# A windowed and an axial attention on one core: the second axis token-major, scores in 32-row tiles, other orders

## The edit

For the second axis, k and v come out of one token-major projection (tokens on the partitions, 512 columns per matmul), so the block turn, the spread of k and the masking of v go; ScalarE reads PSUM twice (high part, and a float32 copy), GpSimd takes the difference, and eight DMAs lay v out by sequence. The gram of that axis is made of four concurrent 32-column tiles. The scores use four 32-row tiles and k masked twofold instead of two 64-row tiles and fourfold. Norm and group-mean matmuls are cut into four diagonal 32x32 tiles. The scatter of the window's v goes from VectorE to ScalarE, and its bias is folded into the output bias at the start. Banks and the orders of all engines are new; TensorE's pipeline goes from five to seven steps.

```diff
-        k_four = sb("k_four", [P, 2, G, NW, 4, N], F16)
+        k_two = sb("k_two", [P, 2, G, NW, 2, N], F16)
...
-        QK_BANK, NORM_BANK, V_BANK, DEN_BANK, PV_BANK, Z_BANK = 0, 4, 5, 1, 3, 7
-        S_BANK, KV_BANK, Q_BANK = (6, 0), (3, 3), (5, 2)
+        QK_BANK, NORM_BANK, V_BANK, DEN_BANK, PV_BANK, Z_BANK = 3, 5, 5, 5, 7, 7
+        S_BANK, KV_BANK, Q_BANK = (0, 5), (5, 0), (3, 4)
...
+            def spread_v_rows(img):
+                reach(sp, kv_lo[1], img)
+                for s in range(8):
+                    rows = slice(SEQ * s, SEQ * s + SEQ)
+                    sp.dma_start(v_wide[1][rows, s].rearrange("p l t n -> p (l t) n"),
+                                 kv[1][rows, :, :, D:2 * D].rearrange("p l t n -> p (l t) n")).then_inc(v_spread, 16)
...
             def window_norms(img):
                 for t in range(2):
-                    last = pe.matmul(ps[:, NORM_BANK + t, :], head16[:], qk_sq[:, t, :], start=True, stop=True)
+                    for q in range(4):
+                        rows = slice(32 * q, 32 * q + 32)
+                        last = pe.matmul(ps[rows, NORM_BANK + t, :], head16[rows, rows], qk_sq[rows, t, :],
+                                         start=True, stop=True)
...
-            def scores(g, img):
+            def scores(img):
...
                         for n, (kp, qp) in enumerate(PASSES):
-                            for t in range(2):
-                                rows = slice(64 * t, 64 * t + 64)
-                                at = q * TOK + w * N
-                                last = pe.matmul(ps[:, S_BANK[g] + t, at:at + N],
-                                                 k_four[rows, kp, g, w, 2 * q:2 * q + 2].rearrange("p h n -> p (h n)"),
+                            for q in range(4):
+                                rows = slice(32 * q, 32 * q + 32)
+                                last = pe.matmul(ps[:, S_BANK[q // 2] + q % 2, at:at + N],
+                                                 k_two[rows, kp, g, w].rearrange("p h n -> p (h n)"),
                                                  qk[rows, 0, qp, g, cols], start=(n == 0), stop=(n == 2))
...
             def axial_kv(a, img):
+                    for t in range(2):
+                        n = 0
+                        for c in range(2):
+                            for wp, xp in PASSES:
+                                last = pe.matmul(ps[:, KV_BANK[a] + t, :], xn[1][:, xp, c * TOK + t * P:c * TOK + t * P + P],
+                                                 w_l1[a]["kv"][:, wp, c, :], start=(n == 0), stop=(n == 5))
...
             def gram_matmuls(a, img):
+                            for n, (kp, vp) in enumerate(PASSES):
+                                for q in range(4):
+                                    own = slice(g * P + 32 * q, g * P + 32 * q + 32)
+                                    dst = ps[32 * q:32 * q + 32, G_BANK[a] + g, t * TOK:(t + 1) * TOK]
+                                    last = pe.matmul(dst.rearrange("p (s e) -> p s e", e=32), kv[1][:, kp, t, own],
+                                                     v_wide[1][:, :, vp, t, own], start=(n == 0), stop=(n == 2))
...
             def group_means(layer, img):
                 for h in range(2):
-                    last = pe.matmul(ps[:, GM_BANK[layer], 0:6].rearrange("p (g v) -> p g v", v=3), group8[:],
-                                     halves[:, :, h, :], start=(h == 0), stop=(h == 1))
+                    for q in range(4):
+                        rows = slice(32 * q, 32 * q + 32)
+                        last = pe.matmul(ps[rows, GM_BANK[layer], 0:6].rearrange("p (g v) -> p g v", v=3),
+                                         group8[rows, rows], halves[rows, :, h, :], start=(h == 0), stop=(h == 1))
...
             def step(k):
+                for img in there(k - 2):
+                    scores(img)
+                for img in there(k - 1):
+                    group_means(0, img)
+                for img in there(k - 4):
+                    gram_matmuls(1, img)
+                for img in there(k - 3):
+                    axial_kv(0, img)
+                    axial_kv(1, img)
+                for img in there(k - 2):
+                    window_den(img)
...
-            over_steps(step, 5)
+            over_steps(step, 7)
...
+            def token_high(img):
+                act.activation(kv[1][:, 0], ps[:, KV_BANK[1]:KV_BANK[1] + 2, :], ACT.Copy).then_inc(kv_hi[1], 1)
+            def token_copy(img):
+                act.activation(kv32[1][:], ps[:, KV_BANK[1]:KV_BANK[1] + 2, :], ACT.Copy).then_inc(kv_copied, 1)
...
+            def spread_v(img):
+                    for b in range(2):
+                        last = act.activation(dst[:, :, DH * b:DH * b + DH], src[:, :, b, :], ACT.Copy, scale=1.0 / WS)
...
             def mask_k(img):
-                for h in range(4):
-                    last = dve.tensor_scalar(dst[:, :, :, h, :], src, four_mask[:, h:h + 1], None, ALU.mult)
+                for h in range(2):
+                    last = dve.tensor_scalar(dst[:, :, :, h, :], src, odd_mask[:, h:h + 1], None, ALU.mult)
```

More of the change, by code:

```diff
@@ L132, in build @@
         w_l0 = {m: sb(f"w_{m}", [P, 2, 2, D], F16) for m in "qkvo"}
-        w_l1 = [{m: sb(f"w{a}_{m}", [P, 2, 2, D], F16) for m in "qkvo"} for a in range(2)]
+        w_l1 = [{m: sb(f"w{a}_{m}", [P, 2, 2, n * D], F16) for m, n in (("q", 1), ("kv", 2), ("o", 1))} for a in range(2)]
         x_in = sb("x_in", [P, 2, 2, D])
@@ L153, in build @@
         kv32 = [sb(f"kv32_{a}", [P, 2, HALF]) for a in range(2)]
[L154 to L158, removed]
+        kv = [sb("kv_0", [P, 2, G * BLOCKS, 32, 2], F16), sb("kv_1", [P, 2, 2, 2 * D], F16)]
+        k_wide = sb("k_wide", [P, G * BLOCKS, 4, 32, 2], F16)
+        v_wide = [sb("v_wide0", [P, G * BLOCKS, 2, 32, 2], F16), sb("v_wide1", [P, 8, 2, 2, D], F16)]
+        gram_both = sb("gram", [P, 2, G * SEQ, 2, DH, 2], F16)
+        gram = [gram_both[:, a] for a in range(2)]
         gram_wide = [sb(f"gram_wide{a}", [P, G * SEQ, 8, DH, 2], F16) for a in range(2)]
@@ L207, in build @@
         k_masked = sem("k_masked")
+        bv_hi = sem("bv_hi")
+        bv_lo = sem("bv_lo")
+        bo_proj = sem("bo_proj")
+        bo_ready = sem("bo_ready")
         v_ready = sem("v_ready")
-        scores_done = [sem(f"scores_done{g}") for g in range(G)]
+        scores_done = sem("scores_done")
         biased = [sem(f"biased{g}") for g in range(G)]
@@ L227, in build @@
         q1_lo = [sem(f"q1_lo{a}") for a in range(2)]
-        k_spread = [sem(f"k_spread{a}") for a in range(2)]
-        v_widened = [sem(f"v_widened{a}") for a in range(2)]
+        k_spread = sem("k_spread")
+        kv_copied = sem("kv_copied")
+        v_spread = sem("v_spread")
+        v_widened = sem("v_widened")
         gram_done = [sem(f"gram_done{a}") for a in range(2)]
@@ L258, in build @@
         stage_out = [kv32[0][:, a, :].rearrange("p (c n) -> p c n", c=2) for a in range(2)]
-        idle = v_wide_both[:].rearrange("p a x q e t -> p (a x q e t)").bitcast(F32)
+        idle = gram_both[:].rearrange("p a b c d e -> p (a b c d e)").bitcast(F32)
         reach_in = idle[:, 0:PAIRS * REL * WIN].rearrange("p (a n) -> p a n", a=PAIRS)
@@ L392, in step @@
             def step(k):
[L393 to L396, removed]
                 for img in there(k - 4):
-                    spread_k(0, img)
-                for img in there(k - 7):
+                    spread_k(img)
+                for img in there(k - 8):
                     store_image(img)
@@ L402, in step @@
                     load_image(img)
-            over_steps(step, 8)
+                for img in there(k - 4):
+                    spread_v_rows(img)
+                    spread_gram(0, img)
+                    spread_gram(1, img)
+            over_steps(step, 9)
             for b in range(2):
@@ L474, in window_v @@
                     pe.wait_ge(w_lo, 4)
[L475 to L478, removed]
+                reach(pe, o1_summed[0], earlier(img, 3))
+                edge(pe, ln_done, img)
+                edge(pe, den_inverted, earlier(img, 1))
+                edge(pe, kv_turned[0], earlier(img, 2))
+                edge(pe, biased[1], earlier(img, 1))
                 edge(pe, v_ready, earlier(img, 1))
@@ L488, in window_v @@
                 last.then_inc(v_proj, 1)
-            def scores(g, img):
+            def scores(img):
                 reach(pe, k_masked, img)
                 reach(pe, qk_lo, img)
[L494 to L504, removed]
+                reach(pe, gram_lo[0], earlier(img, 2))
+                reach(pe, v_ready, img)
+                edge(pe, o1_summed[1], earlier(img, 3))
+                edge(pe, kv_copied, earlier(img, 2))
+                edge(pe, biased[0], earlier(img, 1))
+                edge(pe, o1_summed[0], earlier(img, 3))
+                edge(pe, ln_done, img)
+                edge(pe, den_inverted, earlier(img, 1))
```

(232 more changed lines are left out.)

326 lines of the change are left out of this document (121 added, 205 removed).

## The computation

```python
x = x + window(_gn(x))
x = x + axial(_gn(x))
def window(x):       # xw: 4 windows of 64 tokens, rolled by 4
    q, k, v = xw @ Wq.T, xw @ Wk.T, xw @ Wv.T + bv
    logits = einsum('bhnd,bhmd->bhnm', q/|q|, k/|k|) * scale + 16*sigmoid(bias)
    o = einsum('bhnm,bhmd->bhnd', softmax(masked(logits)), v)
    return o @ Wo.T + bo
def attention(x, w_qkv, w_out):   # per axis; sequences of 16; no softmax
    q, k, v = split(x @ w_qkv)
    dots = einsum('bhie,bhje->bhij', q, k) * d ** -0.5
    return einsum('bhij,bhje->bhie', dots, v) @ w_out
```

## The kernel as it stood

| what | value |
|---|---|
| median of 3 runs | 1037.58 us (1032.95 to 1038.25) |
| the profiled execution's own time | 1042.8 us |
| span of that execution | 1041.0 us |
| PE busy (TensorE matmul) | 963.9 us, 93%, 18068 matmuls |
| DVE busy (VectorE) | 849.4 us, 82% |
| ACT busy (ScalarE) | 612.0 us, 59% |
| POOL busy (GpSimd) | 458.9 us, 44% |
| hardware DMA queue | 432486 packets, 54.65 MB, 31.7% of 16 engines |
| mean granted TensorE clock | 0.973 |
| chain that ended last, by engine | PE 84%, SP queue 4%, DVE 4%, issue 3%, others 5% |

### One profiled run, no edit

How to read it: one execution, slowest core, us unless ns; L and a number is a source line. 1 busy time by engine, 2 the same in 40 slices (tenths; PEclk the granted TensorE clock), 3 DMA queues, 4 the chain that set the end, 5 groups by cost and what they waited for, 6 DMA issues and landing times.

```text
span 1041.0 us, 42676 instructions
## 1 busy us (share of the span) xinstructions
PE 963.9 (93%) x18068; PEld 831.5 (80%) x18068; DVE 849.4 (82%) x1684; ACT 612.0 (59%) x881; POOL 458.9 (44%) x329
## 2 busy tenths in 40 slices
PE   2468999999999999999999999999999999999874
PEld 2347888888888988888888988888888888888763
DVE  3658898888888988888889988888888988888831
ACT  2335566666665666656666666656666666666531
POOL 5123554444445444545455544545455444454420
PEclk9879999999999999999999999999999999999976
DMA  5102323333333333333333333333333333333322
GB/s 165 40 1 43 48 44 55 44 56 56 61 62 58 54 48 52 56 58 59 64 60 59 58 48 46 58 59 57 64 60 57 54 48 50 58 49 50 53 46 48
DMA packets 432673, 57.38 MB, mean 55 GB/s; under 512 B 413268, under 2 KB 431974, under 8 KB 432486
## 3 DMA queue, kind: packets, MB, share of 16 engines
q1 hardware_dynamic: 432486, 54.65, 31.7%
HBM read 12.63 MB, written 8.40 MB: 20 GB/s over the span
## 4 chain that ended last, share of the span: by engine, by line
PE 84%; SPq 4%; DVE 4%; issue 3%; ACT 2%; DMA 2%; POOL 1%; POOLq 0%; DVEq 0%; ACTq 0%
PE ps L433 35%; PE ps L620 8%; PE ps L660 7%; PE ps L643 6%; PE ps L511 5%; PE ps L466 4%; PE ps L484 3%; PE ps L644 3%; PE ps L544 3%; PE ps L526 3%; PE ps L712 2%; SPq L376 2%; PE ps L677 2%; PE ps L693 1%; DMA gram_wide<-gram 1%
## 5 line engine op out<-in xcount | busy, mean ns | idle before, releaser
L949 POOL TENSOR_TENSOR kv<-kv,kv 128x1024 f16<-128x1024 f32 x64 | 152.4, 2381 | 153.4 <-ACT kv L792 153.4
L792 ACT ACTIVATE kv<-kv 128x1024 f16<-128x1024 f32 x64 | 88.0, 1375 | 115.5 <-DVE kv L1108 115.5
L433 PE MATMUL ps<-xn,w_k 128*128 128x256 f16 x1152 | 147.3, 279 | 4.3 <-issue 4.0
L433 PE MATMUL ps<-xn,w_q 128*128 128x256 f16 x1152 | 142.9, 274 | 7.2 <-issue 7.2
L949 POOL TENSOR_TENSOR xn<-xn,xn 128x512 f16<-128x512 f32 x64 | 74.7, 1167 | 163.5 <-ACT xn L822 163.5
L620 PEld LDWEIGHTS ps<-v_wide,k_wide 128*128 128x128 f16 x3072 | 101.7, 98 | 32.7 <-issue 23.1
L433 PEld LDWEIGHTS ps<-xn,w_q 128*128 128x128 f16 x1152 | 110.9, 98 | 20.7 <-issue 7.7
L433 PEld LDWEIGHTS ps<-xn,w_k 128*128 128x128 f16 x1152 | 110.2, 100 | 20.9 <-issue 4.8
L954 POOL TENSOR_TENSOR stat<-stat,small 128x2 f32<-128x2 f32 x64 | 44.1, 689 | 184.3 <-DVE stat L1087 184.3
L643 PE MATMUL ps<-q,gram_wide 128*128 128x32 f16 x2048 | 111.3, 177 | 11.1 <-DMA gram_wide<-gram 11.1
L643 PEld LDWEIGHTS ps<-q,gram_wide 128*128 128x128 f16 x2048 | 108.5, 97 | 13.9 <-DMA gram_wide<-gram 13.2
(11 more groups left out here) (110 smaller groups left out, 1918.2 us busy)
## 6 DMA issues: line engine op xcount, KB each, us to landing
k_wide<-kv SPq DMA_DIRECT2D x256, 64.0 KB, 2.3
gram_wide<-gram SPq DMA_DIRECT2D x512, 32.0 KB, 2.4
x_in<-x SPq DMA_DIRECT2D x32, 128.0 KB, 2.6
x_in<-x SPq DMA_DIRECT2D x64, 64.0 KB, 2.6
out<-y_out SPq DMA_DIRECT2D x32, 128.0 KB, 2.0
out<-y_out SPq DMA_DIRECT2D x64, 64.0 KB, 2.3
probs<-L_conv_w_qkv SPq DMA_DIRECT2D x1, 768.0 KB, 6.7
x<-L_conv_w_qkv SPq DMA_DIRECT2D x1, 768.0 KB, 8.4
```

Source lines behind the costliest of these rows:

```text
L433: last = pe.matmul(dst, w[:, wp, c, m * P:m * P + P], act[:, xp, c * TOK:(c + 1) * TOK], start=(n == 0), stop=(n == 5))
L792: act.activation(halves(kv[a][:], 0), kv32[a][:].rearrange("p t n -> p (t n)"), ACT.Copy).then_inc(kv_hi[a], 1)
L949: return pool.tensor_tensor(dst, whole, high, ALU.subtract)
```

## On the chip

Change in run time: -1.8%.

The changed kernel takes 1019.52 us (median of 4 runs, 1017.75 to 1019.99) against 1037.91 us: a ratio of 0.982, 95% interval 0.9801 to 0.984, so 18.4 us less. The profiled executions differ by more (spans 1041.0 and 1016.0 us), because the profiled execution of before, 1042.8 us, lay above all the timed ones (1032.95 to 1038.64), and that of after, 1017.75 us, is the fastest of its four.

A forecast was written before the change was run, and what follows sets the result against it. The prediction took TensorE to bound the kernel: 1037.6 us, less 22 us saved on TensorE, plus 4 us given back, is near 1020 us. The range was 992 to 1046 us.

The forecast's parts named there:

- TensorE bounds the kernel: Whole kernel: TensorE is busy 99.76 of 100 us mid-kernel, so its time per image, about 30 us, is what counts.
- The token-major projection saves at most 0.1 us: Second axis's k and v projection: twelve matmuls of 512 columns take about what 24 of 256 do.
- The second gram gains nothing: Second axis's gram: 48 matmuls in four concurrent column tiles take 1.5 us, against 1.45 us before.
- The scores save 0.5 us per image: Attention scores: four matmuls at a time instead of two would halve 1.51 us, less issuing costs; 0.5 us taken.
- Norms stay within 0.2 us, group means lose 0.25 us: TensorE's norms (1.72 us) change by at most 0.2 us; group means, twice 0.42 us, may lose a third, 0.25 us.
- Together 0.7 us per image, 22 us: Sum of TensorE's savings: 0.7 us per image, 22 us in all.
- Two more pipeline steps and a kv projection that must wait for the bias addition give back 4 us: Longer pipeline, and kv projection waiting for the bias addition just behind the scores: some 4 us lost in all.
- The way to the other side: TensorE waits about 0.9 us per image for unread banks, ramps 5 us longer: near 1050 us; chance of slower 0.19.
- What the change takes from VectorE buys no time by itself: VectorE, busy 87.81 of 100 us: losing a block turn of 1.25 us, the scatter and half of k's masking gains nothing alone.

The follow-up runs named there:

- the filler: Four extra VectorE additions of 1024 float32 per image, into a buffer nobody reads, added to the changed kernel: 1052.33 us, ratio 1.0154.

## Afterwards

### Why the prediction was right, and where a step of it failed

The forecast of 1020 us was met within 0.5 us, and its mechanism held: TensorE's own time sets the pace, and that time became shorter. The main cause is the finer tiling of two TensorE stages. The old kernel given only those two edits, the attention scores in four 32-row tiles instead of two 64-row tiles and the group means in 32x32 tiles, took 1020.9 us against 1037.7 for the old kernel and 1019.5 for the whole change. Put back one at a time in the changed kernel, the scores cost 10.3 us and the means 5.7 us. That the number came out so close is partly luck: two terms of the sum missed in opposite directions, as told below.

- **TensorE bounds the kernel.** Right: it was busy 497.1 of 500 us mid-kernel before and 494.4 after.
- **The token-major projection saves at most 0.1 us.** Right: 2.59 us per image, against 2.62 by the row that the forecast used (other stages of the same shape) and 2.69 by the stage's own row.
- **The second gram gains nothing.** Right in its kind; it is a little worse. Its matmuls need no less time than before (1.43 us in an image without a gap, 1.45 before), and a gap of up to 1.2 us appears inside the stage in some images, 4.4 us in 500 us. What causes the gap is open. It goes with what runs ahead of it: with the scores put back into 64-row tiles it came to 1.5 us, and with the group means put back into one 128x128 tile none is listed.
- **The scores save 0.5 us per image.** Mis-sized: 0.63 us in the chain of waits (1.51 to 0.88). Of these 20 us only 10.3 reach the end when the edit is undone in the changed kernel; TensorE idles 5.6 of 500 us there, and 1.7 with the scores put back.
- **Norms stay within 0.2 us, group means lose 0.25 us.** The norms cost 0.13 us more in four tiles. The means were counted as twice 0.42 us; the other layer took 0.34. They went from 0.76 to 0.54 us by the chains of the kernels before and after, 0.22 us; against the changed kernel with only the means put back, 0.92 us, it is 0.38.
- **Together 0.7 us per image, 22 us.** Over all images the pace went from 29.56 to 28.80 us per image, 0.76 us. But that holds the filling of the pipeline: from 300 to 800 us it went from 29.39 to 28.94, only 0.44 us, which is 14 us over 32 images.
- **Two more pipeline steps and a kv projection that must wait for the bias addition give back 4 us.** This step failed, in sign too. TensorE's waits mid-kernel show none for that addition, and its idle time outside 130 to 930 us did not grow (71.3 us before, 70.7 after). With 14 of the 18.4 us from the pace mid-kernel, by one profile of each kernel, some 4 us were gained outside it and none given back: the first eight images took 227.3 us instead of 239.8. So the pace gave some 8 us less than forecast, and the time outside the middle some 8 us more. Why the first images go faster was not separated. The idle time that grew is mid-kernel, from 5.8 to 8.3 us in those 800 us.
- **The way to the other side, TensorE waiting 0.9 us per image for banks not read out.** It did not come: mid-kernel TensorE's listed waits are that gap alone, none for VectorE or ScalarE, though ScalarE now has 71 of 100 us instead of 64.
- **What the change takes from VectorE buys no time by itself.** This holds: with tiles alone, and VectorE as busy mid-kernel as ever (441.7 of 500 us), the old order was as fast. But the relief is not left over as room. Four useless VectorE additions per image, which brought it back to the load it had before, made the changed kernel 33 us slower (1052.3 us). The new order consumes the relief: half of VectorE's idle time stands in one wait of 3.6 us for ScalarE's norms, and the way from there round to the next norms leads through VectorE and on through TensorE's q and k projection with some 3.7 us of slack per image. Three of the additions lie in it and took 4.5 us, one of them 2.1 instead of 1.2 because it met GpSimd, so that most of the 33 us hangs on that meeting (an estimate, not run by itself). When the second axis was put back into channel-major form in that order, which took 1057.6 us and, with its masking of v moved to the end, 1073.7 us, TensorE waited at that same projection, 15 us in 500 in either run.

So the rewrite of the second axis, the norms in four tiles, the move of v to ScalarE and the new orders together changed the time by 1.4 us beside the two tile edits, which the intervals (0.9801 to 0.984 and 0.9812 to 0.9857) don't tell from nothing. Mid-kernel they cost time: the old order with the two tile edits takes 28.54 us per image there, the whole change 28.94. The changed kernel makes that up outside this stretch; one profile of each shows it, and its cause was not tested.

### What to carry to other kernels

When one engine fills the time, list its stages by their length in the chain and change only those that get shorter; here two of some seven edits, made alone, gave the time of all of them. Before crediting a large change, put its suspected core alone into the old kernel. Compare the pace mid-kernel and not the total alone: here two totals that agreed, 1020.9 and 1019.5 us, hid paces of 28.54 and 28.94 us per image. An engine's idle share is not its slack: find where the idle time stands, and how much of it a loop through the engine can use.

### What the runs showed of the hardware that was not expected

- Cutting matmuls into diagonal 32x32 tiles helped where few columns stream and not where many do: 8 group-mean matmuls of 6 columns became 32 and took 0.54 us instead of 0.76, while 4 norm matmuls of 512 columns became 16 and took 1.85 us instead of 1.72.
- VectorE additions with both inputs in SBUF held GpSimd up, and were held up: GpSimd's difference for o went from a mean of 1158 to 2208 ns beside the filler, and the filler itself from 1.22 to 2.10 us at the place where the two met (the addition started 0.14 us behind a GpSimd difference of 1.16 us). The Trainium skill, "SBUF — State Buffer", section Who interferes with whom, says that such an addition contends with GpSimd's reads; this run agrees.
